# The opening of a decoder-layer kernel: weights in parts by use, products of ones ahead of the first product, the first keys copied by VectorE

### What is the reference?

```python
q = to_heads(hidden_states @ Wq, DK)          # 16 heads of 64
k = to_heads(hidden_states @ Wk, DK)
v = to_heads(hidden_states @ Wv, DV)          # 16 heads of 128
s = jnp.clip(to_heads(hidden_states @ Ws, M), CLAMP_MIN, CLAMP_MAX)
o = jnp.transpose(_chunk_abc(q, k, v, s), (0, 2, 1, 3))
g = (hidden_states @ Wg).reshape(b, t, H, DV)
o = o * jax.lax.rsqrt(jnp.mean(jnp.square(o), axis=-1, keepdims=True) + EPS) * g_norm_weight
o = o * (g * jax.nn.sigmoid(g))
return o.reshape(b, t, VALUE_DIM) @ Wo
```

### What was edited?

It touches the opening of `attention_abc` and the layout of one weight array.

- The score, query and key weights are laid out in three parts: the score columns of both pairs, then queries and keys of pair 0, then of pair 1, 256 KB each. Step 0 loads, rounds and splits them part by part. Its score products take both pairs at once; queries and keys go by pair.
- Values and gates of step 0 are loaded, rounded and split by pair, 512 KB each.
- The first context features are issued behind the wait for the low halves and behind the next weights.
- `ones` is filled first on GpSimd, and TensorE runs 13 products of ones by ones ahead of its first wait.
- ScalarE takes the exponentials of step 0 before the values, and copies the queries between the two halves of the values. VectorE copies the keys of step 0.
- The wait for the constants moves from ahead of the first product to ahead of the running sums. Three semaphores of the softmax become one that counts further.

```diff
+            for part in range(SQK):
+                sp.dma_start(sqk_raw[:, part], dram["abc_sqk"][0][:, part]).then_inc(s["sqk_in" if part == NP else f"first_in{part}"], 16)
             for p in range(NP):
-                sp.dma_start(sqk_raw[:, p], dram["abc_sqk"][0][:, p]).then_inc(s[f"first_in{p}"], 16)
-            sp.dma_start(vg_raw[:], dram["abc_vg"][0]).then_inc(s["vg_in"], 16)
+                sp.dma_start(vg_raw[:, p], dram["abc_vg"][0][:, p]).then_inc(s["vg_in" if p else "first_vg"], 16)
             sp.dma_start(gw[:], dram["abc_norm"]).then_inc(s["gnorm_in"], 16)
+
+            sp.wait_ge(s["first_split"], SQK)
+            sp.dma_start(sqk_raw[:], dram["abc_sqk"][1]).then_inc(s["sqk_in"], 16)
             sp.dma_start(c_stage[:], dram["ctx_T"][0]).then_inc(s["c_in"], 16)
-
-            sp.wait_ge(s["first_split"], NP)
-            sp.dma_start(sqk_raw[:], dram["abc_sqk"][1]).then_inc(s["sqk_in"], 16)
             sp.dma_start(x_res[:], dram["x_tokens"]).then_inc(s["x_in"], 16)
...
-                    sp.wait_ge(s["vg_split"], i + 1)
+                    sp.wait_ge(s["vg_split"], NP + i)
...
+            pool.memset(const["ones"][:], 1.0).then_inc(s["memsets"], 1)
             pool.memset(causal[:], 1.0)
             pool.memset(ident[:], 1.0)
-            pool.memset(const["ones"][:], 1.0)
...
+            def split_first_vg(p):
+                pool.wait_ge(s["vg_hi_done"], p + 1)
+                one = lambda w: w[:, p].rearrange("p k n -> p (k n)")
+                pool.tensor_tensor(one(w_vg[1]), one(vg_raw), one(w_vg[0]).bitcast(F32), ALU.subtract).then_inc(s["vg_split"], 1)
...
-            split_vg(0)
+            for p in range(NP):
+                split_first_vg(p)
             split_sqk(1)
...
+            def high_first_vg(p):
+                act.wait_ge(s["vg_in" if p else "first_vg"], 16)
+                act.activation(w_vg[0][:, p].rearrange("p k n -> p (k n)"), vg_raw[:, p].rearrange("p k n -> p (k n)"), ACT.Copy).then_inc(s["vg_hi_done"], 1)
...
-            for p in range(NP):
-                act.wait_ge(s[f"first_in{p}"], 16)
-                act.activation(w_sqk[0][:, p].rearrange("p k n -> p (k n)"), sqk_raw[:, p].rearrange("p k n -> p (k n)"), ACT.Copy).then_inc(s["first_hi"], 1)
-            high_vg(0)
+            for part in range(SQK):
+                act.wait_ge(s["sqk_in" if part == NP else f"first_in{part}"], 16)
+                act.activation(w_sqk[0][:, part].rearrange("p a k n -> p (a k n)"), sqk_raw[:, part].rearrange("p a k n -> p (a k n)"), ACT.Copy).then_inc(s["first_hi"], 1)
+            exponentials(0)
+            high_first_vg(0)
+            queries_keys(0)
+            high_first_vg(1)
             act.wait_ge(s["gnorm_in"], 16)
             act.activation(gw[:], gw[:], ACT.Copy, scale=0.5).then_inc(s["gw_ready"], 1)
-            queries_keys(0)
             high_sqk(1)
...
             clip(0)
+            sl.wait_full(dve, "qk", 0)
+            dve.tensor_copy(flat(kT), at("qk", 0)[:, 1, :]).then_inc(s["first_keys"], 1)
             invert_sums(0)
...
+                if i == 0:
+                    pe.wait_ge(s["first_split"], 1)
+                for t in range(TT):
+                    m = project(token_tiles(at("s", i))[:, :, t], w_sqk, lambda z, kd: z[:, 0, :, kd], slice(t * P, (t + 1) * P), True)
                 sl.filled(m, "s", i)
                 sl.wait_free(pe, "qk", i)
-                for a, col in enumerate((WQ, WK)):
-                    for p in range(NP):
-                        m = project(at("qk", i)[:, a, p * T:(p + 1) * T], w_sqk, p, slice(col, col + P), slice(0, T), False)
+                for p in range(NP):
+                    if i == 0:
+                        pe.wait_ge(s["first_split"], 2 + p)
+                    for a in range(2):
+                        m = project(at("qk", i)[:, a, p * T:(p + 1) * T], w_sqk, lambda z, kd: z[:, 1 + p, a, kd], slice(0, T), False)
                 sl.filled(m, "qk", i)
...
+                if i == 0:
+                    pe.wait_ge(s["vg_split"], p + 1)
+                elif p == 0:
+                    pe.wait_ge(s["vg_split"], NP + i)
...
+            pe.wait_ge(s["memsets"], 1)
+            fill_array(pe, const["ones"], at("s", 0)[:, 0, 0:P], 13)
             pe.wait_ge(s["x_split"], 1)
+            scores_queries_keys(0)
             pe.wait_ge(s["consts"], 1)
-            scores_queries_keys(0)
             running_sums(0)
...
                 sl.wait_out(pe, "qk", i)
+                if i == 0:
+                    pe.wait_ge(s["first_keys"], 1)
...
+    sqk = np.stack([ws] + [np.stack([wq[:, :, p], wk[:, :, p]], axis=2) for p in range(NP)], axis=2)
```

More of the change, by code:

```diff
@@ L18 @@
 STEPS = PAIRS // NP
-WQ, WK, WS, WSQK = 0, P, 2 * P, 3 * P
+SQK = 1 + NP
 WVG = 4 * P
@@ L165, in attention_abc @@
         xT = [sb(f"xT_{n}", [P, KD, T], F32R) for n in ("hi", "lo")]
-        sqk_raw, vg_raw = sb("sqk_raw", [P, NP, KD, WSQK]), sb("vg_raw", [P, NP, KD, WVG])
-        w_sqk = [sb(f"w_sqk_{n}", [P, NP, KD, WSQK], F32R) for n in ("hi", "lo")]
+        sqk_raw, vg_raw = sb("sqk_raw", [P, SQK, 2, KD, P]), sb("vg_raw", [P, NP, KD, WVG])
+        w_sqk = [sb(f"w_sqk_{n}", [P, SQK, 2, KD, P], F32R) for n in ("hi", "lo")]
         w_vg = [sb(f"w_vg_{n}", [P, NP, KD, WVG], F32R) for n in ("hi", "lo")]
@@ L264, in _ @@
             pool.memset(neg_half[:], -0.5).then_inc(s["memsets"], 1)
-            pool.wait_ge(s["memsets"], 1)
+            pool.wait_ge(s["memsets"], 2)
             for col in (0, 2 * P):
@@ L332, in high_vg, with exponentials, queries_keys @@
                 act.activation(flat(w_vg[0]), flat(vg_raw), ACT.Copy).then_inc(s["vg_hi_done"], 1)
-            def queries_keys(i):
+            def exponentials(i):
                 sl.wait_out(act, "s", i)
                 act.activation(flat(E), flat(s_clip), ACT.Exp).then_inc(s["e_ready"], 1)
+            def queries_keys(i):
                 sl.wait_full(act, "qk", i)
-                act.activation(flat(qT), at("qk", i)[:, 0, :], ACT.Copy, scale=0.125)
+                last = act.activation(flat(qT), at("qk", i)[:, 0, :], ACT.Copy, scale=0.125)
+                if i == 0:
+                    sl.release(last, "qk", i)
+                    return
                 sl.release(act.activation(flat(kT), at("qk", i)[:, 1, :], ACT.Copy), "qk", i)
@@ L383, in _ @@
                 if i + 1 < STEPS:
+                    exponentials(i + 1)
                     queries_keys(i + 1)
@@ L411, in _ @@
             dve.tensor_tensor(flat(xT[1]), flat(xT_raw), flat(xT[0]).bitcast(F32), ALU.subtract).then_inc(s["x_split"], 1)
-            for p in range(NP):
-                dve.wait_ge(s["first_hi"], p + 1)
-                one = lambda w: w[:, p].rearrange("p k n -> p (k n)")
+            for part in range(SQK):
+                dve.wait_ge(s["first_hi"], part + 1)
+                one = lambda w: w[:, part].rearrange("p a k n -> p (a k n)")
                 dve.tensor_tensor(one(w_sqk[1]), one(sqk_raw), one(w_sqk[0]).bitcast(F32), ALU.subtract).then_inc(s["first_split"], 1)
@@ L487, in _ @@
                 sl.wait_out(dve, "ok", i)
-                dve.tensor_reduce(mx[:], heads(ok), AX.X, ALU.max).then_inc(s["max_ready"], 1)
-                dve.wait_ge(s["max_ready"], i + 1)
+                dve.tensor_reduce(mx[:], heads(ok), AX.X, ALU.max).then_inc(s["soft_step"], 1)
+                dve.wait_ge(s["soft_step"], 3 * i + 1)
                 dve.tensor_tensor(heads(ok), heads(ok), spread(mx), ALU.subtract).then_inc(s["centred"], 1)
                 dve.wait_ge(s["pv_exp"], i + 1)
[L492 to L495, removed]
+                dve.tensor_reduce(sm[:], heads(pv), AX.X, ALU.add).then_inc(s["soft_step"], 1)
+                dve.wait_ge(s["soft_step"], 3 * i + 2)
+                dve.reciprocal(sm[:], sm[:]).then_inc(s["soft_step"], 1)
+                dve.wait_ge(s["soft_step"], 3 * i + 3)
                 dve.wait_ge(s["r_ready"], i + 1)
@@ L538, in _, with project @@
         def _(pe):
-            def project(out, w, p, cols, tokens, weights_move):
+            def project(out, w, cols, tokens, weights_move):
                 for kd in range(KD):
-                    wk = tuple(z[:, p, kd, cols] for z in w)
+                    wk = tuple(cols(z, kd) for z in w)
                     xk = tuple(z[:, kd, tokens] for z in xT)
```

16 lines of the change are left out of this document (7 added, 9 removed).

### Where does the old version spend its time?

How to read it: one execution, slowest core, us unless ns; L and a number is a source line. 1 busy time by engine, 2 the same in 40 slices (tenths; PEclk the granted TensorE clock), 3 DMA queues, 4 the chain that set the end, 5 groups by cost and what they waited for, 6 DMA issues and landing times. The chain is left out here.

```text
span 404.5 us, 6967 instructions; the slowest of 8 cores (400.3 to 404.5 us)
## 1 busy us (share of the span) xinstructions
PE 371.6 (92%) x2612; PEld 344.9 (85%) x2612; DVE 271.3 (67%) x606; ACT 250.7 (62%) x452; POOL 227.2 (56%) x214
## 2 busy tenths in 40 slices
PE   1998999999778989799999999999999999988794
PEld 1988899998778878689999999999999999977773
DVE  2175959778567989638678669669569666563654
ACT  3427474373315665697797787787977978575032
POOL 2437857586426476566666666666576565642130
PEclk9999999999899999899999999999999999999999
DMA  7842360701005005005106006001321301010000
GB/s 204 260 163 81 139 202 9 253 2 52 2 0 170 5 2 207 2 1 193 68 2 230 31 0 254 10 1 53 118 92 53 130 15 40 2 28 26 0 2 13
DMA packets 7520, 31.47 MB, mean 78 GB/s; under 512 B 2112, under 2 KB 2368, under 8 KB 5184
## 3 DMA queue, kind: packets, MB, share of 16 engines
q1 hardware_dynamic: 7488, 31.04, 21.9%
HBM read 30.90 MB, written 0.13 MB: 77 GB/s over the span
## 5 line engine op out<-in xcount | busy, mean ns | idle before, releaser
L139 PE MATMUL b_slot<-wb_hi,ctx_features_hi 128*128 128x256 f32 (+1 forms) x208 | 62.1, 299 | 1.5 <-PEq L162 1.0
L140 PE MATMUL b_slot<-wb_lo,ctx_features_hi 128*128 128x256 f32 (+1 forms) x208 | 58.6, 282 | 0.0
L141 PE MATMUL b_slot<-wb_hi,ctx_features_lo 128*128 128x256 f32 (+1 forms) x208 | 58.2, 280 | 0.0
L1612 PE MATMUL b_slot<-pT,vx 128*128 128x256 f32 (+1 forms) x208 | 51.8, 389 | 3.0 <-ACT rsum_rows L1133 2.5
L748 POOL TENSOR_TENSOR wb_lo<-wb_raw,wb_hi 128x512 fp32r<-128x512 f32 (+1 forms) x16 | 38.5, 2409 | 18.9 <-DVE q_lo L1293 7.6
L1612 PEld LDWEIGHTS b_slot<-pT,vx 128*128 128x128 f32 (+1 forms) x208 | 39.0, 194 | 7.7 <-ACT pT L1105 2.8
L1305 DVE TENSOR_REDUCE mxp<-b_slot 128x1 f32<-128x800 f32 (+1 forms) x32 | 30.9, 986 | 15.0 <-PE b_slot L141 14.9
L139 PEld LDWEIGHTS b_slot<-wb_hi,ctx_features_hi 128*128 128x128 f32 (+1 forms) x208 | 38.3, 184 | 2.4 <-issue 1.6
L1090 ACT ACTIVATE probs_cross<-b_slot,mxx 128x800 f32<-128x800 f32 (+1 forms) x32 | 29.4, 926 | 16.3 <-DVE mxx L1309 15.9
L140 PEld LDWEIGHTS b_slot<-wb_lo,ctx_features_hi 128*128 128x128 f32 (+1 forms) x208 | 38.3, 184 | 0.6
L141 PEld LDWEIGHTS b_slot<-wb_hi,ctx_features_lo 128*128 128x128 f32 (+1 forms) x208 | 38.5, 185 | 0.0
(11 more groups left out here) (326 smaller groups left out, 1151.4 us busy)
## 6 DMA issues: line engine op xcount, KB each, us to landing
wb_raw<-dram_w_group SPq DMA_DIRECT2D x8, 1024.0 KB, 8.9
vg_raw<-dram_abc_vg SPq DMA_DIRECT2D x4, 1024.0 KB, 7.3
wp_raw<-dram_w_proj SPq DMA_DIRECT2D x8, 512.0 KB, 4.0
sqk_raw<-dram_abc_sqk SPq DMA_DIRECT2D x3, 768.0 KB, 6.3
wo_raw<-dram_abc_wo SPq DMA_DIRECT2D x4, 512.0 KB, 4.6
ff_raw<-dram_w_gate SPq DMA_DIRECT2D x2, 1024.0 KB, 7.0
ff_raw<-dram_w_up SPq DMA_DIRECT2D x2, 1024.0 KB, 6.9
ff_raw<-dram_w_down SPq DMA_DIRECT2D x2, 1024.0 KB, 6.5
```

What stands on the lines that cost most here:

```text
L139: pe.matmul(out, lh, rh, start=first, stop=False, **kw)
L140: pe.matmul(out, lh, rl, start=False, stop=False, **kw)
L141: return pe.matmul(out, ll, rh, start=False, stop=last, **kw)
L1612: last = pe.matmul(at("OX", g)[:, 0, 0:2 * P], vx[g % 2][0:r, t], pT[m % 2][0:r, i], start=t == 0, stop=t == CT - 1)
```

### How long did it take before?

| | |
|---|---|
| time before, median of 3 runs | 407.32 us (406.69 to 407.65) |
| span of the profiled execution, slowest core | 404.5 us |
| spans of the 8 cores in it | 400.3 to 404.5 us |
| TensorE busy | 371.6 us, 92% |
| VectorE, ScalarE, GpSimd busy | 67%, 62%, 56% |
| first product on the slowest core | 8.35 us |

### Did it help?

Change in run time: -1.6%.

| | before | after |
|---|---|---|
| median of 4 runs | 407.28 us | 400.24 us (399.9 to 402.27) |
| ratio, 95% interval | | 0.9844 (0.9822 to 0.9867) |
| spans of the cores in the profiled execution | 400.3 to 404.5 us | 395.2 to 398.2 us |
| the profiled execution's own time | not given | 400.21 us |

What follows compares the result with a forecast made beforehand. TensorE, busy 92%, was taken to bound the kernel behind a late, slow opening. Earlier weights, wide products and a raised clock bring running sums from 18.06 to 11.35: 407.3 - 6.7 = 400.6 us, range 399.2 to 404.4.

Steps and rivals of the forecast that it cites:

- (A): Main case: clock up before the first real product, running sums 6.7 us earlier, 400.6 us; chance 0.44.
- Products of ones, "3.4 more": Opening: products of ones raise the clock, so 36 products take 4.3 us instead of 7.7, 3.4 more off.
- (C): Rival: ones do nothing for the clock, which rises 7.2 to 10.4 us after 7.05; 404.3 us; chance 0.12.
- (B): Rival: clock rises 7.2 to 10.4 us after the first product of ones; 402.1 us at its middle; chance 0.22.
- Score products by both pairs, "2.55 us": Opening: 24 products of 128 columns become 12 of 256, 2.55 us off at 0.213 us each.
- Order and size of the transfers: Opening weights in three parts of 256 KB: first product moves from 8.35 to 7.05, 1.3 us off.
- (D): Rival: smaller transfers land later, delaying values and pair 1's low half; 401.3 to 402.8 us; chance 0.08.
- SP's queue: Context features issued behind the next weights: weights near 14 just fit, features near 16.5 hidden by 7 us.
- The two trade places: Landing times of next weights and context features swap: weights near 14, features near 16.5.
- Values by pair: Step 0 values by halves: first split at 14.5, TensorE needs it at 14.8, fits by 0.3 us.
- First keys by VectorE: Opening: one VectorE copy of about 0.7 us at 11.3; decayed keys keep the same lead and shift.
- Rival (E): Slower: TensorE's waits make the clock fall more often; a 3.4 us stretch at 0.51 costs 1.7 us; chance 0.06.

Runs made afterwards that it cites:

- Run 1: Changed kernel without the 13 products of ones: 401.77 us, ratio 0.9878 to the kernel before.
- run 2: Changed kernel with step 0 score products as 24 of 128 columns: with ones 401.22 us, ratio 0.9854; without ones 405.52 us, ratio 0.9971.
- run 6: Changed kernel with step 0 values loaded, rounded and split in one piece: 404.56 us, ratio 0.9944 to the kernel before.
- run 8: Changed kernel with the first keys copied by ScalarE, not VectorE: ratio 0.9838, beside 0.9838 of the changed kernel.
- run 4: Kernel before with only the 13 products of ones added (memset of ones first): 405.64 us, ratio 0.9972.
- run 9: Changed kernel with 7, 2 and 7 products of the identity in three later TensorE waits: 398.17 us, ratio 0.9786 to the kernel before.
- run 7: Changed kernel with the first context features issued early, as before the change: 401.38 us, ratio 0.9872 to the kernel before.

### Why the prediction held, and where its steps did not

- **The end.** 400.6 us was forecast, 400.24 measured, by case (A). Its sum lay on the right rows: running sums 11.35 forecast and 11.49 found, first value product 14.8 and 14.92, decayed keys 17.45 and 17.80, scores of step 1 22.8 and 23.21. That TensorE bounds the first layer and carries a shift on, is borne out by the end of the kernel: the slowest core's span is 6.3 us shorter.
- **Products of ones, "3.4 more".** The clock was up before the first product or by its second, as (A) has it, but this share was not right. The step behind it took the 7.2 to 10.4 us of the earlier trace rows as the delay of an opening without ones, in case (C) too. Run 1 gives 3.1 to 5.7 us and 1.4 us of time, not the 3.7 us of (C). The rows for the right reading stood in the text (2.0 us after the first wide product on core 2), but I used them only for the ones and not for the score products. (B) counted the same delay from the first product of ones and is refuted by the rows: 3.3 to 5.9 us. (Its sum has a slip: with the rise at 9.9 its own spacings give 12.6, not 12.3.)
- **Score products by both pairs, "2.55 us".** At the lower level that is their direct price; its effect on the clock was left out. By runs 1 and 2 this edit carries the most where no ones run, 3.8 us. The two edits overlap: from the run that has neither, the wide products alone bring 3.8 us, the ones alone 4.8 (run 2, with ones), both 5.2, so their shares cannot be added. The total held all the same, because it was worked out from the opening with both edits in place and not from the shares.
- **Order and size of the transfers.** ScalarE had the score columns at 4.93, not 5.6, on the slowest core; products started at 6.43, not 7.05, and on cores 2 and 5 the ones themselves set that start. On the slowest core that earlier start was of no use: the low half of pair 0 was there at 8.46 (8.4 forecast), and the running sums hang on that. Pair 1 was not late. The 1.3 us of this term agree with the 1.2 us that run 2 without ones leaves to all the edits but ones and wide products; no run tells the order of the transfers from their size. (D) did not occur: no value copy waited. The Trainium skill, DMA: Bandwidth & Descriptors, section Bandwidth, would have transfers batched to 1 MiB or more. Here the 1,024 KB of values in one piece, with one copy and one split, cost 1.0% against two halves (run 6), so the measurement decides for the halves: what counted was when the first half could be worked on.
- **SP's queue.** "The two trade places" failed: the weights took 6.7 us from issue, and both landed 2 us later than worked out (15.8 and 18.9 against 14 and 16.5). The slack of 7 us on the features took the one, and TensorE showed no wait for the other.
- **Values by pair.** Needed, as forecast; without it 2.9 us of wait. The prediction gave 0.3 us of slack, the trace shows 1.2, since the exponentials could run at 9.70.
- **First keys by VectorE.** Forecast at nothing, measured at nothing (run 8).
- **Rival (E).** The clock did not fall in the opening of the changed kernel, and behind it no oftener than before: the mean granted clock of the eight cores is 0.992 in 45 executions of the kernel before, 0.992 and 0.994 in the two measurements of the changed one. In runs 4 and 6 it did just what (E) describes, for 10 us in the one, and with 4.4 us for 2.65 us of work in the other. Its price for a stretch is of the right size: the two of core 0, at 0.57 and 0.58, come to 2.9 us by it, and run 9 takes them away and gains 0.6%, 2.3 us.

### What carries over to other kernels?

Look at the spacing of the first products on every core, not at the clock that a view prints for the opening: if 256 columns stand 0.21 us apart, ask which form the first products have and how long TensorE stood still ahead of them. In this kernel products without use paid only where real ones followed with hardly a gap: 6 of them brought nothing, 13 brought 1.4 us (4.8 where the real ones were narrow), and 26 lost 4.1 us against the 13. And a wait of some 2 us in the middle of a kernel that TensorE bounds can cost more than its length, so filling it is worth a try: three such places together gave 2.3 us here, and steadier times.

### What was not expected of the hardware?

- Float32 products with 128 moving columns took as long as those with 256 at either level (0.213 and 0.11 us), and the clock stayed at half for 9.5 us from the first of them on a core that ran without a pause (run 2, without ones). In run 4, on core 6, it stayed at half for 10 us behind a wait although it had been up.
- Whether the clock falls behind a wait differs from core to core in one execution: in run 6 all eight wait 2.2 to 2.5 us, five fall and three do not. The slowest of eight cores nearly always pays: its mean clock is 0.987 to 0.990 in seven of eight executions of the changed kernel.
- The 768 KB of the next weights took 6.3 us from issue behind a queued 800 KB in the kernel before, 6.7 without it ahead in the changed one, and 7.9 with it ahead again in run 7.
